# Row scatters of the second pass without a wait behind every four, and results of tiles between the last fours

**Profiler page.** One profiled execution on the slowest core, in us unless ns is written; L12 is line 12 of the kernel. 1 busy time (PEld: TensorE's weight loads), 2 busy tenths in 40 slices (PEclk: granted clock), 3 DMA queues, 4 the chain that ended last, 5 costly groups with the idle time before them and its releaser, 6 DMA issues.

```text
span 1196.2 us, 22507 instructions
## 1 busy us (share of the span) xinstructions
PE 888.7 (74%) x6345; PEld 765.9 (64%) x6345; DVE 644.4 (54%) x1309; ACT 501.9 (42%) x1215; POOL 662.8 (55%) x593
## 2 busy tenths in 40 slices
PE   3346758566898699997898838887876867865984
PEld 3335657455876587786678726676765756764874
DVE  5664133423158597896889998787761511210222
ACT  4433524233635274644645415744334333422432
POOL 2574435545487766356766546356655455555552
PEclk9999868778898799998999978999997888987996
DMA  8313212352114421045112121232222124522763
GB/s 262 106 60 90 56 36 48 73 153 67 44 60 88 131 54 41 23 105 114 33 39 51 21 99 55 65 66 63 48 60 53 44 63 108 133 82 68 161 183 118
DMA packets 170489, 96.44 MB, mean 81 GB/s; under 512 B 137713, under 2 KB 154407, under 8 KB 169605
## 3 DMA queue, kind: packets, MB, share of 16 engines
q1 hardware_dynamic: 152420, 59.29, 21.4%
q0 software_dynamic: 17952, 35.71, 9.7%
HBM read 25.77 MB, written 52.35 MB: 65 GB/s over the span
## 4 chain that ended last, share of the span: by engine, by line
PE 37%; another core or an unknown queue 16%; DVE 13%; issue 13%; POOL 7%; DMA 6%; ACT 6%; SPq 1%; ACTq 1%; POOLq 0%; DVEq 0%
PE bank L977 16%; PE bank L960 10%; POOL x_sorted L586 7%; DMA x_sorted<-hl,slots_all 4%; PE bank L862 3%; ACT h_f L764 2%; DVE y_sb L1430 2%; PE bank L848 1%; PE bank L875 1%; PE bank L971 1%; DVE prod L1211 1%; DVE prod L1165 1%; DVE prod L1176 1%; ACT prod L621 1%
## 5 line engine op out<-in xcount | busy, mean ns | idle before, releaser
L603 POOL DMA_INDIRECT y_pairs<-y_sb,tile_ids x305 | 350.6, 1149 | 346.1 <-issue 235.7
L764 ACT ACTIVATE h_f<-bank,b_cols 128x256 f32<-128x256 f32 (+1 forms) x736 | 265.8, 439 | 434.2 <-PE bank L960 261.5
L586 POOL DMA_INDIRECT x_sorted<-hl,slots_all x256 | 303.6, 1186 | 173.1 <-issue 79.0
L977 PE MATMUL bank<-w_sb,h_f 128*128 x2440 | 351.6, 298 | 30.3 <-issue 17.6
L977 PEld LDWEIGHTS bank<-w_sb,h_f 128*128 128x128 f32 x2440 | 322.4, 210 | 38.8 <-issue 34.1
L960 PE MATMUL bank<-xsT,w_hl 128*128 128x256 f16 (+1 forms) x2208 | 265.9, 271 | 54.4 <-ACT h_f L764 27.4
L960 PEld LDWEIGHTS bank<-xsT,w_hl 128*128 x2208 | 201.8, 105 | 96.5 <-issue 69.0
L1430 DVE TENSOR_TENSOR y_sb<-bank,tile_ids 128x256 f32<-128x256 f32 (+1 forms) x184 | 68.8, 375 | 341.1 <-remote 152.7
L971 PE MATMUL bank<-b_hl,ones_b 128*128 x184 | 49.8, 271 | 96.5 <-DVE y_sb L1430 72.6
L971 PEld LDWEIGHTS bank<-b_hl,ones_b 128*128 128x128 f16 x184 | 18.8, 102 | 114.7 <-issue 112.3
L1211 DVE TENSOR_TENSOR prod<-score,qkv 128x2304 f32<-128x2304 f32 x32 | 81.6, 2550 | 0.2
(11 more groups left out here) (159 smaller groups left out, 837.5 us busy)
## 6 DMA issues: line engine op xcount, KB each, us to landing
y_in<-y_pairs SPq DMA_DIRECT2D x28, 512.0 KB
x_sorted<-no_rows SPq DMA_DIRECT2D x7, 720.0 KB
y_pairs<-y_sb,tile_ids POOLq DMA_INDIRECT x305
x_sorted<-hl,slots_all POOLq DMA_INDIRECT x256
x_sorted<-no_rows SPq DMA_DIRECT2D x56, 72.0 KB
x_sb<-in_L_attn_x SPq DMA_DIRECT2D x3, 1024.0 KB, 6.4
out<-x_sb SPq DMA_DIRECT2D x3, 1024.0 KB
xsT<-x_sorted SPq DMA_TRANSPOSE x184
```

What stands on the lines that cost most here:

```text
L586: pool.indirect_dma_start(out=x_sorted[p], out_offset=bass.IndirectOffsetOnAxis(ap=slots_all[:, at:at + 1], axis=0), in_=hl[:, c % 2, i // ...
L603: pool.indirect_dma_start(out=y_pairs, out_offset=bass.IndirectOffsetOnAxis(ap=tile_ids[:, t.n % IDS, i, 0:1].bitcast(U32), axis=0), in_=y ...
L764: ins = act.activation(h_part(t, b)[:, k, :], bank[h_banks.uses[u][0]][:, k * t.slots:(k + 1) * t.slots], ACT.Gelu, bias=b1_cols[:, bass.d ...
L977: ins = pe.matmul(into[:, half, :], h_part(t, c // t.per)[:, c % t.per, half * P:(half + 1) * P], w2_flat[:, bass.ds((e * HC + c) * D, D)] ...
```

**Starting point.**

| what | value |
|---|---|
| median of 3 runs | 1202.18 us (1196.59 to 1202.54) |
| the profiled execution | 1198.03 us |
| its span in the profile | 1196.2 us |
| TensorE, busy | 888.7 us (74%) |
| GpSimd (POOL), busy | 662.8 us (55%) |
| VectorE (DVE), busy | 644.4 us (54%) |
| ScalarE (ACT), busy | 501.9 us (42%) |
| row scatters, L586, x256 | 303.6 us busy, 1186 ns each |
| result scatters, L603, x305 | 350.6 us busy, 1149 ns each |
| share of row scatters in the chain that ended last | 6.5% issuing (L586), 4.2% landing |

**Computes.**

```python
x = x + 0.5 * _L0_ffn_ref(_layernorm(x), Wg, bg, W1, b1, W2, b2)
x = x + _L0_attn_ref(_layernorm(x), Wq, Wk, Wv, Wo)
x = x + 0.5 * _L0_ffn_ref(_layernorm(x), Wg, bg, W1, b1, W2, b2)
...
def _L0_ffn_ref(x, Wg, bg, W1, b1, W2, b2):
    scores = softmax(xt @ Wg + bg)
    topk_probs, topk_idx = jax.lax.top_k(scores, 2)
    h = gelu(einsum('nd,edh->enh', xt, W1) + b1)     # 128 -> 512
    eo = einsum('enh,ehd->end', h, W2) + b2          # 512 -> 128
    eo = transpose(eo, (1, 0, 2))
    sel = take_along_axis(eo, topk_idx[:, :, None], axis=1)
    return einsum('nk,nkd->nd', topk_probs, sel)
```

**Change tried.** The wait behind every four scatters of pass 1 is taken out; the place where GpSimd's order may go over to results, after four and after eight scatters, stays. In the order, the last three fours of the last group had no result between them; now one tile's result goes behind the first of the three and two tiles' results behind the second.

```diff
-BURST = 4
...
 POOL_ORDER = (
...
-    "yyyyyyyyyyssssssssyyyyyyyysyysyyyysyyyssssyyyyyysyyyyyysyyyyyyyyyyysssyyyyyyyyyyyysyyyyyysssyyyyyyyyyyyyyyyyyy"
+    "yyyyyyyyyyssssssssyyyyyyyysyysyyyysyyyssssyyyyyysyyyyyysyyyyyyyyyyysssyyyyyyyyyyyysyyyyyysysyysyyyyyyyyyyyyyyy"
...
                             in_=hl[:, c % 2, i // 2, i % 2, :], in_offset=None).then_inc(rows_scattered[c % 2], DMA)
-                        if f and (i + 1) % BURST == 0:
-                            pool.wait_ge(rows_scattered[c % 2], q * SCATTERS + (c // 2 * (2 * JQ) + i + 1) * DMA)
-                            carry_waits(pool)
-                            if i + 1 < 2 * JQ:
-                                yield
+                        if f and i + 1 == JQ:
+                            yield
                     yield
```

**After the run.** The kernel now needs 2.0% more time.

The change took 1229.74 us (median of 10 runs, 1216.01 to 1241.45) against 1201.57 us of the kernel before (10 runs): a ratio of 1.0205, 95% interval 1.0165 to 1.0246. It is slower by some 28 us. The profiled run took 1229.35 us, with a span of 1227.5 us; mean granted TensorE clock 0.883 (before 0.897). The ratios here compare fast runs alone: two of the change's ten runs, at 1235.72 and 1241.45 us, lie over 1.5% above its fastest and are left out of them.

A forecast was written before the change was run, and what follows sets the result against it. It took VectorE's attention to fill the stretch before 760 us and TensorE to hang on results leaving the ring of four after 800 us; 3.4 + 3 + 12 = 18 us off 1202 gave 1184 us, 1166 to 1200 in 8 of 10 cases.

The forecast's parts named there:

- The waits cost GpSimd some 2.4 us each, 66 us from 550 us on, and the change removes them.: Pass 1, behind each four row scatters: removes waits of 50.6 us ahead of rows and 15.1 us ahead of results.
- What GpSimd gains is a gain, of which a part reaches the end: 18 us, 4 of them by the new order.: From 550 us on: 3.4 + 3 + 12 = 18 us of the removed waits reach the end.
- the first run of row scatters: Unbroken run of eight fours before group 1's run in pass 1: an estimated 3 us won.
- TensorE's wait for the first tile of group 1: Pass 1: TensorE waited 3.35 us for its rows there; 3.4 us counted as won.
- Behind 800 us, 12 of 32 us reach the end.: Results and rows share GpSimd: seven waits (17 us) plus 15.1 us ahead of results are 32 us; 12 reach the end.
- The tiles put between the last fours win 4 us.: Near the end, where TensorE stood 8.84 us for a result behind three fours: some 4 us won, within the 12.
- On the other side, scatters pile up in the queue and results land late: 1216 us.: Six results on TensorE's path land 2.3 us later each, 14 us lost; slower given 0.09.

The follow-up runs named there:

- thin rows: Changed kernel in the old order, waits out, pass 1 rows of 64 bytes instead of 576, tiles loading constant columns: 1226.7 us against 1199.78 us, 1.016.

**Why the prediction was wrong.**

The main cause of the 28 us: in pass 1, VectorE, ScalarE and SyncE wait for TensorE's finished matmuls, and while GpSimd issues indirect scatters one behind the other, those signals come late, many only when the run of scatters is over. The wait behind every four had cut these runs. Without it they grew to 18, 32 and 24 scatters in the three stretches in which the kernel lost 11.9, 6.8 and 12.1 us. Between 545 and 1095 us, ScalarE's longest idle time ahead of a gelu with no recorded finish behind it went from 8.3 to 16.3 us. With the waits taken out and the order left alone the kernel took 1227.9 us, against some 1200 us before; with a pause of 1.8 us of GpSimd's own work in the place of each wait it took 1196.8 us, all of the loss back.

- *The waits cost GpSimd some 2.4 us each, 66 us from 550 us on, and the change removes them.* Right: 50.6 us of waiting ahead of rows and 15.1 us ahead of results are gone, and the refill of the row buffers waits 10.6 instead of 23.5 us for landings.
- *What GpSimd gains is a gain, of which a part reaches the end: 18 us, 4 of them by the new order.* This is the step that failed. It took the waits as cost only and TensorE as free of what GpSimd does. Of the 18 us, 3 stood for the first run of row scatters, where 11.9 us were lost, and 3.4 for TensorE's wait for the first tile of group 1. That wait of 3.35 us did vanish, as forecast, but the tile begins 16.0 us later.
- *Behind 800 us, 12 of 32 us reach the end.* None did: at 802 us the same result was 17.9 us late and at 1122 us 31.7 us. (One of the waits counted here, 2.3 us, lay at 619 us.)
- *The tiles put between the last fours win 4 us.* They won none that can be measured: with the new order alone the ratio was 1.0005 [0.9975, 1.0036]. TensorE's wait of 8.84 us for a result became one of 8.40 us for the next part's rows, so the term was about 0 instead of 4 us.
- *On the other side, scatters pile up in the queue and results land late: 1216 us.* The side came true, the mechanism not. A result's scatter landed 5.0 us behind its issue in the median of those that the profile shows, before 5.1 us, and landings of rows became less of a wait, not more. With rows of a ninth of the bytes and no waits the kernel took 1226.7 us, with the same three steps.

Could it be seen before? The kernel before had it in its rows: from 545 us to 1095 us VectorE's results and ScalarE's gelu waited 117.5 us in 27 times for signals that no recorded finish explained. Twenty of the 27 waits ended in a break of GpSimd's scattering, 0.2 to 2.0 us behind its last scatter, though runs of scatters filled some two thirds of that time. The prediction looked at what GpSimd waited for and never at who was let go by its standing still.

The Trainium skill, SBUF — State Buffer, section "Who interferes with whom", says of the engines' access to SBUF that "PE and ACT never wait on anyone". No run here shows TensorE or ScalarE waiting for such an access. Free access is not free progress, though: beside GpSimd's run at 555 us, TensorE's result was taken 13.1 us behind the recorded end of its matmuls.

What stays open: whether TensorE itself stands or only its signals are late (the ends of matmuls are modelled in these records), and which path the scatters' issuing and the signals share. Late signals are likelier: behind the matmuls whose result VectorE took at 572.17 us, TensorE has later ones on record that started at 560.09, 564.38 and 565.63 us. The runs show when the signals come and that a break in the issuing brings them; they don't show the path. A break also gives the packets on their way time to land, and the thin rows left the number of packets as it was, so packets in the queue, by number and not by bytes, are not ruled out. Shorter or rarer pauses were not tried.

**What to carry to other kernels.**

A wait that looks idle may be the only gap in which another engine gets through: before taking it out, look at who goes on while the engine stands, not only at what it waits for. Where GpSimd issues many indirect transfers beside an expert layer on TensorE, try a break in the run every few of them, with work that depends on nothing; here about 2 us behind each four were enough. But check which engine heads the chain in each stretch: waits behind each four of pass 0 too won up to 18.9 us, and all of it was given back 170 us later (1199.1 us, no difference).

**What the hardware did that was not expected.**

- A run of indirect scatters (0.96 us each, 0.30 us apart) delayed the signals of TensorE's matmuls to other engines: three engines that had waited for them went on within 0.23 us of each other, 2.3 us behind the run's last scatter at 569.83 us, and again within 0.18 us at 916.46 to 916.64 us, 2.7 us behind one that ended at 913.81 us. A ninth of the bytes in each scatter made no difference (1226.7 us, without waits).
- Where VectorE runs long operations with two inputs, a scatter is stretched itself. The timeline of the changed kernel in the attention:

```profile
725.00 2.54 DVE L1207 TENSOR_TENSOR prod<-score,qkv 128x2304 f32<-128x2304 f32 x1
725.14 3.23 POOL L585 DMA_INDIRECT x_sorted<-hl,slots_all  x1 [0.30 <-issue]
```

The scatter that takes 0.96 us elsewhere ends 0.83 us behind VectorE's operation. Worked out from the changed kernel's timelines, 51 of the 71 scatters beside this operation or its like on `prod<-qkv` took over 1.2 us, and none of the 22 beside VectorE's long reductions, which have one input. The Trainium skill, SBUF — State Buffer, section "SBUF: two separate sides", has VectorE and GpSimd share a pair of ports by an exclusive lock, also for a VectorE operation with two inputs in SBUF beside a GpSimd operation that reads SBUF. The trace agrees, with 3.23 us instead of 0.96, though no run here shows which ports a scatter uses.
